# Four slots for the sorted rows, loaded in pairs, and a TensorE loop over four tiles

## What was changed

There are four row slots instead of two, which lie in BIG where srow, the sender's buffer, now lies as well. Load g goes to slot g & 3. SyncE lets two loads (an even tile and the odd one behind it) be in flight at once: load g waits until s_ld has reached 32 for each whole pair ahead of it. TensorE's transpose of a tile waits for both loads of its pair. The counts that stand for free slots start at 4 instead of 2, and TensorE's loop has four tiles in its body instead of two.

```diff
@@ -43,7 +43,7 @@
 FRING = 8
 XRING = 14
 FOUT = 4
-YSLOTS = 4
+YSLOTS, RSLOTS = 4, 4
 
 
@@ -96,7 +96,7 @@
         XRES = LATE[:, 0:2 * HID].rearrange("p (i n) -> p i n", i=2)
         row = LATE[:, 2 * HID:4 * HID].rearrange("p (i n) -> p i n", i=2)
         ksum1 = LATE[:, 4 * HID:5 * HID]
-        BIG = sb("BIG", [P, 4112])
+        BIG = sb("BIG", [P, 4112 + 2 * ROW + 4])
 
         bkv = BIG[:, 0:1024]
@@ -110,9 +110,10 @@
         prod = BIG[:, 3072:3584]
         on = BIG[:, 3584:4096]
 
-        XR, SG, HX, TAIL = 0, 2 * ROW, 2 * ROW + 2 * FFN, ROW - W_COL
+        SG, HX, TAIL = 0, 2 * FFN, ROW - W_COL
         WR = HX + 4 * P
-        xr = BIG[:, XR:SG].rearrange("p (i n) -> p i n", i=2)
+        XR = 4112 + 2 * ROW - RSLOTS * ROW
+        xr = BIG[:, XR:XR + RSLOTS * ROW].rearrange("p (i n) -> p i n", i=RSLOTS)
         hx = BIG[:, HX:WR].rearrange("p (i n) -> p i n", i=2)
         PADROW = WR + RING * TAIL
         padrow = BIG[:, PADROW:PADROW + 2 * ROW].rearrange("p (b n) -> p b n", b=2)
@@ -120,7 +121,7 @@
         same = [BIG[:, COMPARE + i * MAX_TILES:COMPARE + (i + 1) * MAX_TILES] for i in range(COMPARES)]
         yb = X
         bq = sb("bq", [P, HEADS * HEAD_DIM])
-        srow = sb("srow", [P, 2, ROW])
+        srow = BIG[:, 4112:4112 + 2 * ROW].rearrange("p (i n) -> p i n", i=2)
 
         kvs0 = sb("kvs0", [P, KV_HEADS * (HEAD_DIM + 1)])
@@ -164,7 +165,7 @@
         step = bq[:, ES:ES + 2 * EXPERTS].rearrange("p (i n) -> p i n", i=2)
         high_mark, low_mark = wg[:, 0, :], wg[:, 1, :]
 
-        sign, keep = BIG[:, 4104:4106], BIG[:, 4106:4108]
+        sign, keep = BIG[:, 4112 + 2 * ROW:4112 + 2 * ROW + 2], BIG[:, 4112 + 2 * ROW + 2:4112 + 2 * ROW + 4]
         table = bq[0:1, 2 * ES:2 * ES + 4 * EXPERTS].bitcast(i32).rearrange("p (i n) -> p i n", i=4)
         words = bq[0:1, 7 * ES - EXPERTS:7 * ES]
@@ -338,15 +339,15 @@
                 sp.dma_start(sorted_dram[bass.ds(row, P), :], padrow[:, 0, :]).then_inc(done, 16)
 
             def load_rows(g):
-                s = g & 1
+
                 row = sp.value_load(at_tile[0:1, 2, bass.ds(g + 2, 1)], min_val=0, max_val=PAGES * PAGE)
                 sp.wait_ge(s_T, g + 1)
                 stand(sp)
                 sp.wait_ge(s_wr, g + 1)
                 stand(sp)
-                wait(sp, s_ld, 16 * g)
+                wait(sp, s_ld, g // 2 * 32 if isinstance(g, int) else (g >> 1) * 32)
                 stand(sp)
-                sp.dma_start(BIG[:, at(XR, s, ROW, ROW)], sorted_dram[bass.ds(row, P), :]).then_inc(s_ld, 16)
+                sp.dma_start(BIG[:, at(XR, g & (RSLOTS - 1), ROW, ROW)], sorted_dram[bass.ds(row, P), :]).then_inc(s_ld, 16)
 
             def load_x2(f, r):
                 sp.dma_start(fx[:, bass.ds(r, 1), :, :].rearrange("p a j n -> p (a j) n"),
@@ -430,7 +431,7 @@
 
         def moe_pe(pe):
 
-            pe.sem_inc(s_T, 2)
+            pe.sem_inc(s_T, RSLOTS)
             pe.sem_inc(s_U, 1)
             pe.sem_inc(s_H, 1)
@@ -447,12 +448,12 @@
                 last = nc.tensor.matmul(bank[6 + i][0:1, 0:MAX_TILES], col[:, i:i + 1], iota_g[:, :], start=True, stop=True)
             last.then_inc(s_tmm, 1)
 
-            def rows_t(g, s):
-
-                pe.wait_ge(s_ld, 16 * g + 16)
+            def rows_t(g, i, p):
+                s = i % 2
+                pe.wait_ge(s_ld, 64 * p + (32 + 32 * (i // 2)))
                 pe.wait_ge(s_exl, g)
                 for k in range(KC):
-                    last = nc.tensor.transpose(et[s][:, k * P:(k + 1) * P], xr[:, s, k * P:(k + 1) * P], ident[:, :])
+                    last = nc.tensor.transpose(et[s][:, k * P:(k + 1) * P], xr[:, i, k * P:(k + 1) * P], ident[:, :])
                 last.then_inc(s_T, 1)
 
             def up(g, s, e, off):
@@ -492,24 +493,24 @@
                 now, before = word & (EXPERTS - 1), word >> 6
                 return now, (now & (WSETS - 1)) * WSET, (before & (WSETS - 1)) * WSET
 
-            pe.wait_ge(s_ld, 16)
+            pe.wait_ge(s_ld, 32)
             for k in range(KC):
                 last = nc.tensor.transpose(et[0][:, k * P:(k + 1) * P], xr[:, 0, k * P:(k + 1) * P], ident[:, :])
             last.then_inc(s_T, 1)
             pe.wait_ge(s_tiles, 1)
             pairs = pe.value_load(pair_n[0:1, 0:1], min_val=TOKENS * TOP_K // P // 2, max_val=PAGES // 2)
 
-            with pe.Fori(0, pairs) as p:
-                for s in range(2):
-                    g = 2 * p + s
+            with pe.Fori(0, pairs >> 1) as p:
+                for i in range(RSLOTS):
+                    g, s = RSLOTS * p + i, i % 2
                     e, now, before = experts_at(g)
-                    rows_t(g + 1, 1 - s)
+                    rows_t(g + 1, (i + 1) % RSLOTS, p + (i + 1) // RSLOTS)
                     up(g, s, e, now)
                     act_t(g - 1, 1 - s)
                     down(g - 2, s, before)
 
             total = 2 * pairs
-            rows_t(total + 1, 1)
+            rows_t(total + 1, 1, pairs >> 1)
             act_t(total - 1, 1)
             down(total - 2, 0, experts_at(total)[2])
             down(total - 1, 1, experts_at(total + 1)[2])
@@ -526,7 +527,7 @@
                 nc.scalar.activation(high_mark[:, bass.ds(e, 1)], mhalf[:, :], ACT.Copy).then_inc(s_ehx, 1)
 
             def rows_high(g, parity):
-                act.wait_ge(s_T, g + 3)
+                act.wait_ge(s_T, g + RSLOTS + 1)
                 act.wait_ge(s_U, g)
                 nc.scalar.activation(XHF[:, at(0, parity, HID, HID)], PS[:, at(ET, parity, HID, HID)], ACT.Copy).then_inc(s_exh, 1)
@@ -723,16 +724,16 @@
             dve.sem_inc(s_exl, 1)
             dve.sem_inc(s_h, 2)
             dve.sem_inc(s_hl, 2)
-            dve.sem_inc(s_wr, 2)
+            dve.sem_inc(s_wr, RSLOTS)
             dve.sem_inc(s_aid, 1)
 
             def tail_at(g):
                 return ((g + RING) & (RING - 1)) * TAIL
 
             def rows_low(g, parity):
-                dve.wait_ge(s_T, g + 3)
+                dve.wait_ge(s_T, g + RSLOTS + 1)
                 dve.wait_ge(s_aid, g)
-                nc.vector.tensor_copy(BIG[:, bass.ds(tail_at(g) + WR, TAIL)], BIG[:, at(XR + W_COL, parity, ROW, TAIL)]).then_inc(s_wr, 1)
+                nc.vector.tensor_copy(BIG[:, bass.ds(tail_at(g) + WR, TAIL)], BIG[:, at(XR + W_COL, (g + RSLOTS) & (RSLOTS - 1), ROW, TAIL)]).then_inc(s_wr, 1)
                 dve.wait_ge(s_exh, g + 1)
                 nc.vector.tensor_tensor(XLF[:, at(0, parity, HID, HID)], PS[:, at(ET, parity, HID, HID)],
@@ -740,7 +741,7 @@
             def gate(g, parity, e):
                 dve.wait_ge(s_sg, g + 1)
                 dve.wait_ge(s_H, g + 1)
-                dve.wait_ge(s_wr, g + 3)
+                dve.wait_ge(s_wr, g + RSLOTS + 1)
                 w = BIG[:, bass.ds(tail_at(g) + e + WR, 1)]
                 nc.vector.scalar_tensor_tensor(BIG[:, at(HX, parity, 2 * P, P)], BIG[:, at(SG, parity, FFN, P)], w,
...
```

More of the change, by code:

```diff
@@ L559, in moe_act @@
                 all_high(e)
-            act.wait_ge(s_T, 3)
+            act.wait_ge(s_T, RSLOTS + 1)
             nc.scalar.activation(XHF[:, 0:HID], PS[:, ET:ET + HID], ACT.Copy).then_inc(s_exh, 1)
-            act.wait_ge(s_T, 4)
+            act.wait_ge(s_T, RSLOTS + 2)
             nc.scalar.activation(XHF[:, HID:2 * HID], PS[:, ET + HID:ET + 2 * HID], ACT.Copy).then_inc(s_exh, 1)
@@ L763, in moe_dve @@
             for i in range(2):
-                dve.wait_ge(s_T, 3 + i)
+                dve.wait_ge(s_T, RSLOTS + 1 + i)
                 nc.vector.tensor_copy(BIG[:, WR + i * TAIL:WR + (i + 1) * TAIL], BIG[:, XR + i * ROW + W_COL:XR + (i + 1) * ROW]).then_inc(s_wr, 1)
```

## What the kernel has to compute

```python
logits = x @ wg.T                                   # 4096 tokens x 32 experts
weights, idx = top_k(softmax(logits), 8)
weights = weights / sum(weights)
xs = x[t_s]                                         # rows, sorted by expert
g = ragged_dot(xs, w1, group_sizes)                 # 512 -> 192, by expert
u = ragged_dot(xs, v1, group_sizes)
h = silu(g) * u
ys = ragged_dot(h, w2, group_sizes)                 # 192 -> 512
out = zeros((T, 512)).at[t_s].add(ys * w_s[:, None])
x = x + layernorm(out)
```

## The kernel as it stood

| | |
|---|---|
| median of 3 runs | 2557.26 us (2552.01 to 2558.42) |
| the profiled execution's own time | 2553.31 us |
| its span | 2551.6 us |
| mean granted TensorE clock | 0.95 of full speed |
| PE busy | 2268.2 us (89% of the span) |
| DVE, ACT, POOL busy | 62%, 51%, 37% |
| expert stage, TensorE's part | about 1200 to 2480 us |
| PE busy, 1200 to 1400 us | 176.90 of 200 us, granted clock 0.92, DMA 160 GB/s |
| PE busy, 1800 to 2000 us | 191.51 of 200 us, granted clock 0.99, DMA 142 GB/s |

### One profiled run, no edit

The page is one execution under the profiler, slowest core; times in us unless marked ns, Lnnn a source line. Parts: engine busy times, 40 slices in busy tenths (PEclk is TensorE's granted clock), DMA queues, the critical chain, the costliest instruction groups (busy, mean ns, idle before and its releaser), DMA issues.

```text
span 2551.6 us, 70378 instructions
## 1 busy us (share of the span) xinstructions
PE 2268.2 (89%) x11850; PEld 1937.5 (76%) x11851; DVE 1574.7 (62%) x4987; ACT 1312.0 (51%) x2794; POOL 955.4 (37%) x1132
## 2 busy tenths in 40 slices
PE   7999899999989999982898898879999898989980
PEld 5887588888868888871797787768888787978970
DVE  4455567777767777763565655555565565666446
ACT  3343556666656656641455555445555554555443
POOL 1112025555535555555133333323333333423332
PEclk9999999999999999995899999989999999999995
DMA  3333103233333333335688877777786777877777
GB/s 117 92 113 116 58 34 127 105 125 106 128 127 120 120 112 126 108 114 211 158 139 177 177 152 162 164 198 167 149 155 130 181 159 182 143 176 148 140 130 286
DMA packets 165569, 359.22 MB, mean 141 GB/s; under 512 B 21248, under 2 KB 21248, under 8 KB 165376
## 3 DMA queue, kind: packets, MB, share of 16 engines
q0 software_dynamic: 60512, 144.74, 28.3%
q1 hardware_dynamic: 104992, 213.78, 28.0%
HBM read 178.77 MB, written 179.66 MB: 140 GB/s over the span
## 4 chain that ended last, share of the span: by engine, by line
PE 27%; DMA 12%; SPq 6%; issue 5%; DVEq 1%; DVE 1%; ACT 1%; POOL 1%; ACTq 0%; POOLq 0%
DMA BIG<-sorted_rows 9%; PE bank L466 5%; PE bank L468 5%; PE bank L467 5%; PE bank L455 3%; DMA moe_sum<-Y,aidx 2%; SPq L330 2%; PE bank L483 2%; PE bank L484 1%; PE bank L485 1%; PE bank L487 1%; PE bank L486 1%; PE bank L476 1%; SPq L349 1%; ACT BIG L600 1%
## 5 line engine op out<-in xcount | busy, mean ns | idle before, releaser
L1486 POOL DMA_INDIRECT moe_sum<-Y,aidx x276 | 431.8, 1565 | 867.7 <-issue 492.2
L966 PE MATMUL bank<-WB,XH 128*128 128x512 f32 x1536 | 479.2, 393 | 0.0
L466 PE MATMUL bank<-WB,XL 128*128 x1104 | 407.4, 369 | 6.7 <-issue 2.2
L467 PE MATMUL bank<-WB,XH 128*128 x1104 | 381.3, 345 | 0.0
L468 PE MATMUL bank<-WB,XH 128*128 x1104 | 381.0, 345 | 0.0
L966 PEld LDWEIGHTS bank<-WB,XH 128*128 128x128 f32 x1536 | 290.4, 189 | 59.6 <-issue 0.5
L966 PE MATMUL bank<-WB,XL 128*128 128x512 f32 x768 | 315.7, 411 | 10.2 <-DVE XL L1273 10.2
L966 PE MATMUL bank<-WB,SH 128*128 128x512 f32 x1024 | 319.4, 393 | 0.0
L1552 POOL DMA_INDIRECT sorted_rows<-srow,pos x256 | 265.7, 1038 | 95.4 <-issue 95.4
L745 DVE SCALAR_TENSOR_TENSOR BIG<-BIG,bank x276 | 95.9, 347 | 332.4 <-ACT BIG L536 261.9
L547 ACT ACTIVATE Y<-bank x278 | 166.8, 600 | 184.2 <-PE bank L487 171.3
(11 more groups left out here) (225 smaller groups left out, 4493.0 us busy)
## 6 DMA issues: line engine op xcount, KB each, us to landing
BIG<-sorted_rows SPq DMA_DIRECT2D x280, 274.0 KB
Y<-x_in SPq DMA_DIRECT2D x64, 256.0 KB, 2.8
RAW<-w_in SPq DMA_DIRECT2D x16, 768.0 KB
LATE<-w_in SPq DMA_DIRECT2D x16, 768.0 KB
sorted_rows<-BIG SPq DMA_DIRECT2D x33, 274.0 KB, 4.4
moe_sum<-LATE SPq DMA_DIRECT2D x34, 256.0 KB, 3.0
LATE<-x_in SPq DMA_DIRECT2D x32, 256.0 KB, 3.1
RAW<-wo_in SPq DMA_DIRECT2D x16, 512.0 KB, 3.5
```

Of the source, the lines that this page charges most:

```text
L466: nc.tensor.matmul(eu[s][:, 0:UP], XL[:, s, k, :], wh, start=k == 0, stop=False)
L467: nc.tensor.matmul(eu[s][:, 0:UP], XH[:, s, k, :], wh, start=False, stop=False)
L966: last = nc.tensor.matmul(ps, w, m, start=start and i == 0, stop=stop and i == len(terms) - 1)
L1486: nc.gpsimd.indirect_dma_start(acc_dram[:, :], bass.IndirectOffsetOnAxis(aidx[:, s:s + 1], 0), rows, None, compute_op=ALU.add).then_inc(s_ ...
```

## Expected

TensorE was taken to set the end from about 1200 to 2480 us. +31 us at expert changes, less about 10 and about 2 us, made +19 on 2557: 2576 us, stated as 2574, range 2530 to 2605 us.

## On the chip

The edit cost 1.0% of the run time.

The changed kernel took 2582.93 us (median of 4, 2581.33 to 2584.93) against 2556.95 us before (2552.01 to 2558.42). The ratio is 1.0105, with a 95% interval of 1.0088 to 1.0123: 26 us slower. The profiled execution took 2582.25 us, with a span of 2580.5 us against 2551.6, so the two traces differ by 28.9 us.

What follows compares the result with a forecast made beforehand.

Steps and rivals of the forecast that it cites:

- Where the waits lie: From about 1200 to 2480 us, TensorE's row-load waits, 74.9 us in 22 waits, were placed where the expert changes.
- The slots hardly bring the late load forward: At a change of expert, SyncE issues in program order behind weights awaiting conversion, so it gains at most 1.4 us.
- The batch's new wait: At changes of expert, tiles also wait for their pair's other load: +0.3 us if first+4 is even, +2.5 if odd.
- The sum over the places: Over 22 changes of expert, half of each kind: 11 x 0.3 + 11 x 2.5 = +31 us.
- The give-back elsewhere: Stretches where single loads in series, nearly as long as a tile, held the pace should give back about 10 us.
- The four-tile loop: TensorE's loop over four tiles removes branches that TensorE does not wait on; no gain or loss counted.
- At the start: The first tiles should give back about 2 us.
- The strongest way to the other side: Weights not the limit: most of 74.9 us goes, clock recovers, about 2475 us; chance of faster by over 0.3%: 0.26.

## Review

### Why the prediction was right

The prediction said 2574 us, in a range of 2530 to 2605, and slower as the likeliest; 2582.93 us was measured, against 2556.95 before. The main cause is the batch's wait: TensorE may transpose a tile only when both loads of its pair have landed, and at a change of expert the second load of a pair is held up behind the next expert's weights. The kernel with four slots and the same loop, but one load in flight and each tile waiting for its own, took 2520.61 us; with TensorE's pair wait added to that, and nothing else, it took 2604.81 us.

Below, "first" is the first tile of a new expert. The load of tile first+4 is the first that SyncE issues behind the weights of a later expert; it is the late one. The places that are compared are six changes of expert at which first is odd and two at which it is even, chosen so that they do not overlap. Point by point:

- **Where the waits lie: right.** The prediction put TensorE's 74.9 us of waits for row loads at the changes of expert. In the kernel before, the 106 tiles near a change (the six from first+2 on) took 5.36 us each, the 114 elsewhere 3.94 us. With the change the first group went from 568.3 to 599.9 us, the second from 448.9 to 447.3 us.
- **The slots hardly bring the late load forward: right for the issuer, wrong for the load.** The prediction said that SyncE, which issues in program order, would stop at the conversion that the weights wait for, and so gain at most 1.4 us at the change it was worked from. SyncE's waits for that conversion rose from 2.0 us in all to 139.5 us, and at that change the load went out 1.5 us sooner, seen from the transpose of first+2. But it was used 4.0 us sooner (9.39 us behind that transpose instead of 13.42), as it took 4.46 us from issue to use instead of 6.95. Over the six odd places the late load was used 11.6 us behind first+2 instead of 13.4 us, so 1.8 us were gained, between nothing and 4.0 us. The padding rows are a candidate: at that change they went out 0.7 us ahead of the weights before, and 6.3 us ahead of them after. That these bytes make up the difference was not tried by itself.
- **The batch's new wait: right, with luck in the size.** Forecast were +2.5 us for a place with an odd first tile and +0.3 us for an even one. Over the five tiles from first+1 to first+6 the odd places went from 26.67 to 29.60 us (+2.9), the even ones from 27.45 to 27.85 us (+0.4). But single odd places lie between -0.1 and +5.7 us, and the one that the forecast was worked from is that with -0.1 (27.08 to 26.96 us), since its load came 4.0 us sooner. Another step was missed too: the tile behind the wait was to follow 3.9 us later, and at the odd place whose first tile is 79 it took 6.2 us, as the clock had fallen to a mean of 0.61 of full speed. In the kernel before, the late tile was one further on, and its successor paid the same (6.08 us at 0.61), so it nearly cancels. As a mean of the six, the loss is 4.4 us right behind the wait, of which 1.5 us come back one tile later.
- **The sum over the places: right, partly by luck.** Forecast were +31 us; the tiles near a change lost 31.6 us. That is 35.5 us lost at the changes, less 3.9 us won by the first six tiles from tile 2 on. It was counted as 22 places, half odd; the trace has more odd than even ones, and short experts whose places overlap, so the agreement is closer than its terms deserve.
- **The give-back elsewhere: mis-sized.** Stretches in which single loads in series held the pace were to give back about 10 us. There is such a stretch: in the kernel before, row loads make up 82.5% of the chain of waits from 1900 to 2000 us. But only 14 of the 114 tiles elsewhere took more than 4.0 us, and they gave back 4.1 us (59.1 to 55.0). The other 100 went from 3.90 to 3.92 us each and lost 2.5 us. So 1.6 us came back instead of 10, and this is the term that accounts for most of the 9 us by which the forecast was too low. The four-tile loop had been put at nothing. In all five kernels with four slots and that loop, these 100 tiles took 3.92 to 3.94 us each; whether the loop or the slots cost the 0.02 us no run shows. The last 56 tiles, with four changes of expert among them, lost 2.6 us. At the start the forecast was 2 us, and more came: tile 1 was transposed 3.7 us earlier (1214.07 instead of 1217.81 us), besides the 3.9 us above.
- **The strongest way to the other side** was that rows requested two tiles sooner would arrive in time, with about 2475 us. It did not happen with the change. With the row loads moved ahead of the weights in SyncE's program, from four to six tiles ahead, the kernel took 2487.69 us, with row-load waits of 21.3 us instead of 117.4 us: the size of that way was about right.

Two rules of the Trainium skill bear on it. The Trainium skill, "DMA: Bandwidth & Descriptors", section "Queues, rings and completion order", says that the transfers which SyncE issues share one row of rings, in which each DMA engine takes them in order. The traces fit that: at the change to the expert of tile 79, behind the full weights the row load took 6.01 us from issue to use, behind a quarter of them 2.73 us. They do not tell this order from a shared bandwidth. The Trainium skill, "TensorE: Matmul & The Clock Gate", section "HAM oscillation — how this bites in real kernels", says that a wait for a DMA between bursts of matmuls can leave the next burst at the low clock. The traces agree: after a wait of 7.25 us the next tile took 6.19 us at a mean granted clock of 0.61; with its own wait of 2.56 us it took 4.32 us at 1.00.

### What to carry to other kernels

More buffers help a transfer only as far as the program of its issuer lets it run ahead. Look for what the issuer must do between two loads, here a wait for a conversion and 1280 KB of weights, and ask whether the loads can be moved ahead of it. With the four slots in place that was worth 95 us here; no run tried it with two, where a load must also wait for its slot.

A batch on one semaphore makes its first member as late as its last, so it costs where something slow falls between the two. Work out what each half of such a pair waits for, once for the slow thing in front of the pair and once for it in the middle.

A chain of waits that runs through a transfer tells what holds the pace, not what would be won: compare the pace with that of undisturbed work first, and count the tiles that are slower.

### What the runs showed of the hardware

- What TensorE did in the stretch before a tile went with the clock of that tile. With a wait of 2.56 us for the load, in a stretch of 7.05 us of which it was busy for 4.36, the next tile had the full clock. With one of 2.74 us, in a stretch of 8.62 us of which it was busy for 4.55, the four transposes behind it took 1.11 us instead of 0.60, and the tile 6.65 us at a granted clock of 0.56. The last wait alone, 2.56 against 2.74 us, hardly tells the two apart.
- Fewer and shorter waits came with more of the full clock. In the kernel in which each tile waits for its own load, rows of four transposes that took over 1.0 us fell from 18 to 6 and the mean granted clock rose from 0.941 to 0.954, beside a fall of the row-load waits from 117.4 to 48.8 us.
- Two row loads in flight won more than they cost: with one in flight and the same pair wait the kernel took 2604.81 us, with two 2582.93 us.
